# Two attention layers: the first layer's scores as stacked 128-row passes, its values through other PSUM banks

**Profiler page.** One profiled execution on the slowest core, in us unless ns is written; L12 is line 12 of the kernel. 1 busy time (PEld: TensorE's weight loads), 2 busy tenths in 40 slices (PEclk: granted clock), 3 DMA queues, 4 the chain that ended last, 5 costly groups with the idle time before them and its releaser, 6 DMA issues. The chain is left out here.

```text
span 3664.6 us, 66640 instructions
## 1 busy us (share of the span) xinstructions
PE 3475.9 (95%) x23680; PEld 2976.6 (81%) x23680; DVE 2141.9 (58%) x3559; ACT 1825.5 (50%) x3447; POOL 994.6 (27%) x852
## 2 busy tenths in 40 slices
PE   5999999999999899999999999989999999999999
PEld 3787787787788788778778778769898898988988
DVE  2487487487478568658748748753444434444442
ACT  2477377377477567657737737732121221212211
POOL 1235135144234324424414514511010111101100
PEclk8999999999999999999999999999999999999999
DMA  7321421422322322232142141121111211112101
GB/s 262 102 70 47 136 67 51 129 58 65 111 67 67 113 67 60 86 94 67 53 130 64 53 133 55 51 101 50 58 41 64 69 48 58 41 64 70 47 24 35
DMA packets 132882, 277.31 MB, mean 76 GB/s; under 512 B 19520, under 2 KB 85184, under 8 KB 130752
## 3 DMA queue, kind: packets, MB, share of 16 engines
q1 hardware_dynamic: 132544, 272.83, 23.7%
HBM read 193.09 MB, written 46.14 MB: 65 GB/s over the span
## 5 line engine op out<-in xcount | busy, mean ns | idle before, releaser
L1030 POOL TENSOR_SCALAR probs<-probs,inverse 128x1024 f32<-128x1024 f32 x512 | 574.4, 1122 | 1340.4 <-DVE inverse L957 1338.1
L859 ACT ACTIVATE probs<-slot,neg_max 128x1024 f32<-128x1024 f32 x512 | 570.4, 1114 | 404.5 <-DVE neg_max L951 404.5
L961 DVE TENSOR_TENSOR pt_lo<-turn,pt_hi 128x512 fp32r<-128x512 f32 x1024 | 700.8, 687 | 70.0 <-ACT pt_hi L867 56.1
L867 ACT ACTIVATE pt_hi<-turn 128x512 fp32r<-128x512 f32 x1024 | 609.8, 596 | 201.9 <-PE turn L755 199.7
L755 PE MATMUL turn<-tables,probs 128*128 128x128 f32 x4096 | 646.4, 280 | 38.2 <-DVE pt_lo L961 24.1
L755 PEld LDWEIGHTS turn<-tables,probs 128*128 128x128 f32 x4096 | 449.1, 140 | 234.5 <-issue 146.6
L951 DVE TENSOR_REDUCE neg_max<-slot 128x1 f32<-128x1024 f32 x512 | 624.4, 1220 | 25.2 <-PE slot L742 20.2
L771 PE MATMUL mix<-pt_hi,vt 128*128 128x256 f32 x2048 | 494.9, 323 | 13.0 <-DVE k_lo L928 10.4
L741 PE MATMUL slot<-k_hi,q_own 64*128 64x512 f32 x1024 | 453.4, 443 | 12.0 <-DVE probs L967 9.2
L742 PE MATMUL slot<-k_hi,q_other 64*128 64x512 f32 x1024 | 454.9, 444 | 0.0
L771 PE MATMUL mix<-pt_lo,vt 128*128 128x256 f32 x2048 | 409.8, 281 | 0.0
(11 more groups left out here) (139 smaller groups left out, 7257.4 us busy)
## 6 DMA issues: line engine op xcount, KB each, us to landing
x_in<-x SPq DMA_DIRECT2D x120, 512.0 KB, 4.2
w_qk<-w_split_dram SPq DMA_DIRECT2D x96, 512.0 KB, 3.7
w_vo<-w_split_dram SPq DMA_DIRECT2D x64, 512.0 KB, 4.9
q_other<-q_own SPq DMA_DIRECT2D x256, 128.0 KB, 2.4
probs<-x SPq DMA_DIRECT2D x32, 512.0 KB, 5.0
x<-probs SPq DMA_DIRECT2D x32, 512.0 KB, 6.1
y<-x SPq DMA_DIRECT2D x32, 512.0 KB, 4.3
out<-y SPq DMA_DIRECT2D x32, 512.0 KB, 3.0
```

The source lines that it names most:

```text
L859: nc.scalar.activation(probs[:, k, :], slot[:, r.slot(("S", i, e)), :], ACT.Exp, bias=neg_max[:, k:k + 1], accum_out=total[:, k:k + 1]).th ...
L867: nc.scalar.activation(pt_hi[:, a], turn[:, a % 2], ACT.Copy).then_inc(turn_hi, 1)
L961: nc.vector.tensor_tensor(pt_lo[:, a], turn[:, a % 2], f(pt_hi[:, a]), ALU.subtract).then_inc(turn_lo, 1)
L1030: nc.gpsimd.tensor_scalar(probs[:, k, :], probs[:, k, :], inverse[:, k:k + 1], 1.0, ALU.mult, ALU.mult).then_inc(probs_ready, 1)
```

**Timings so far.**

- median of three runs: 3672.24 us (3670.72 to 3673.39)
- the profiled execution's own time: 3666.43 us
- its span: 3664.6 us
- TensorE matmul busy (PE): 3475.9 us, 95%
- TensorE weight load busy (PEld): 2976.6 us, 81%
- VectorE busy (DVE): 2141.9 us, 58%
- ScalarE busy (ACT): 1825.5 us, 50%
- GpSimd busy (POOL): 994.6 us, 27%
- mean granted TensorE clock: 0.982 of full
- DMA: 277.31 MB in 132882 packets, q1 queue 23.7% of 16 engines

**Reference program.**

```python
n = group_norm(x)                                   # 32 groups
q, k, v = split(einsum('dc,bchw->bdhw', qkv_w, n))  # per head: 64 channels each
attn = softmax(q^T k / sqrt(512))                   # 1024 x 1024 per head
o = einsum('bnchw,...->...', attn, v)
x = out_w @ o + out_b + x
# second layer: one head of 512 channels, same form
```

**Modification.** Keys and queries of both heads of a pair are stored so that a score matmul has 128 rows. For each head, `k_both` has the high part of the keys in rows 0 to 63 and the low part in rows 64 to 127; `q_both` has the same part of the queries in both row halves, once for the high and once for the low part. Two passes of two column halves then make all four products (low-low included). ScalarE and VectorE write an item into a staging tile (`stage`), and four DMA transfers put its pieces in place; ScalarE writes the next item after they have landed. The turned key weights, with their stores at the start and their loads, go. The values are projected one 128-position tile at a time into the banks of the transposes and the mixes, ahead of and between the first four score blocks. All eight items of the next image's first pair are projected before that image starts. The output of a mix is split per 256 columns instead of 512.

```diff
-        q_own = sb("q_own", [P, 2, N], F32R)
-        q_other = sb("q_other", [P, 2, N], F32R)
-        k_hi = sb("k_hi", [P, 2, N], F32R)
-        k_lo = sb("k_lo", [P, 2, N], F32R)
+        q_both = sb("q_both", [P, 2, 2, N], F32R)
+        k_both = sb("k_both", [P, 2, 2, N], F32R)
+        stage = sb("stage", [P, 2, QU], F32R)
...
-        ring = Slots([], order(False), ("V", "S"), ("V", "GN", "OUT"))
+        ring = Slots([], order(False), ("S",), ("GN", "OUT"))
...
+        def v_bank(v):
+
+            return mix[:, v % 2] if v % 4 >= 2 else turn[:, v % 2].rearrange("p a n -> p (a n)")
...
-            def copy_q(b, g, n):
-
-                sp.wait_ge(proj_read, item_number(b, g, n) + 1)
-                for own, other in ((slice(0, HD), slice(HD, P)), (slice(HD, P), slice(0, HD))):
-                    sp.dma_start(f(q_other[own, :, cols_of(n)]), f(q_own[other, :, cols_of(n)])
-                                 ).then_inc(q_copied[n - Q], 16)
+            def copy_item(b, g, n):
+
+                rows = (slice(0, HD), slice(HD, P))
+                src = f(staged(b, g, n))
+                sp.wait_ge(proj_read, item_number(0 if b is None else b, g, n) + 1)
+                for e in range(2):
+                    for part in range(2):
+                        if n < Q:
+                            sp.dma_start(f(k_both[rows[part], g % 2, e, cols_of(n)]), src[rows[e], part]).then_inc(copied(0, g, n)[0], 16)
+                        else:
+                            sp.dma_start(f(q_both[rows[part], e, :, cols_of(n)]), src[rows[e]]).then_inc(copied(0, g, n)[0], 16)
...
                 def scores(s, e):
...
-                    own, other = (slice(HD, P), slice(0, HD)) if e else (slice(0, HD), slice(HD, P))
                     at = r.slot(("S", s, e))
-                    first, second = slot[:, at, 0:HALF], slot[:, at, HALF:2 * HALF]
-                    for n, (part, k) in enumerate(((0, k_hi), (0, k_lo), (1, k_hi))):
-                        nc.tensor.matmul(first, q_own[own, part, qs], k[own, g % 2, 0:HALF], start=(n == 0), stop=(n == 2))
-                        mm = nc.tensor.matmul(second, q_other[other, part, qs], k[other, g % 2, HALF:N],
-                                              start=(n == 0), stop=(n == 2))
+                    for part in range(2):
+                        for half in range(2):
+                            cols = slice(half * HALF, (half + 1) * HALF)
+                            mm = nc.tensor.matmul(slot[:, at, cols], q_both[:, e, part, qs], k_both[:, g % 2, e, cols],
+                                                  start=(part == 0), stop=(part == 1))
                     mm.then_inc(slot_full, 1)
...
-                for s in range(LAG):
-                    scores(s, 0)
+                project_v(0)
+                project_v(1)
+                scores(0, 0)
+                scores(0, 1)
+                project_v(2)
+                project_v(3)
+                project_v(4)
+                scores(1, 0)
+                scores(1, 1)
+                project_v(5)
+                project_v(6)
+                project_v(7)
...
             def item_hi(b, s, g, n):
...
+                if b is not None:
+                    act.wait_ge(*copied_last(b, g, n))
+                elif n >= TURNS:
+                    act.wait_ge(*copied(0, g, n - TURNS))
+                nc.scalar.activation(staged(b, g, n)[:, 0], mix[:, s % 2, QU:2 * QU], ACT.Copy,
+                                     scale=1.0 if n < Q else SCALE).then_inc(proj_hi, 1)
```

More of the change, by code:

```diff
@@ L31 @@
 CHUNKS = W_Q1
-W_K_TURNED = CHUNKS
 T_KBQ, T_QBK, T_BOTH, T_ONES = range(4)
@@ L478, in attend_heads @@
         mix = ctx.enter_context(nc.psum_tensor("mix", [P, 2, HALF], F32))
-        x_loaded = [sem("x_loaded0"), sem("x_loaded1")]
+        x_loaded = [sem(f"x_loaded{i}") for i in range(KT)]
         qk_loaded = [sem("wk_loaded"), sem("wq_loaded")]
-        q_copied = [sem(f"q_copied{i}") for i in range(QUARTERS)]
+        item_copied = [sem(f"item_copied{i}") for i in range(TURNS)]
         v_loaded = [sem(f"wv_loaded{i}") for i in range(4)]
@@ L526, in item_number @@
                 return item_number(b + 1, 0, n)
-            return b * ITEMS + ((AHEAD + LATER) if g == 0 else PER_PAIR).index(n) + len(PER_PAIR) * g
+            return b * ITEMS + PER_PAIR.index(n) + len(PER_PAIR) * g
         def items_until(b, s, last):
-            return b * ITEMS + len(AHEAD) + sum(len(items_at(i, last)) for i in range(s + 1))
+            return b * ITEMS + len(PER_PAIR) + sum(len(items_at(i, last)) for i in range(s + 1))
         def order(last):
@@ L536, in order @@
                 items.append(("S", s, 0))
+                items.append(("S", s, 1))
                 if s in (MEANS_AT, VARS_AT):
                     items.append(("GN", s))
[L539 to L541 removed]
             return items + [("OUT", m) for m in range(KT)]
[L544 removed]
+        ring = Slots([], order(False), ("S",), ("GN", "OUT"))
         ring_last = Slots([], order(True), ring.act_kinds, ring.dve_kinds, ring)
@@ L549, in cols_of, with x_tile, x_count, copied @@
             return slice(n % QUARTERS * QU, (n % QUARTERS + 1) * QU)
[L551 to L558, removed]
+        def v_bank(v):
+            return mix[:, v % 2] if v % 4 >= 2 else turn[:, v % 2].rearrange("p a n -> p (a n)")
+        def x_tile(ct, normed):
+            return x_in[:, ct % 2]
+        def x_count(b, normed):
+            return b * 32 + (32 if normed else 16)
+        def copied(b, g, n):
+            number = item_number(0, g, n)
+            return item_copied[number % TURNS], b * (COPIES * ITEMS // TURNS) + COPIES * (number // TURNS + 1)
+        def copied_last(b, g, n):
+            return copied(b, g, n - 1) if n > K else copied(b, g - 1, LATE)
+        def staged(b, g, n):
+            return pt_hi[:, n % TURNS] if b is None else stage
         def x1_tile(m):
@@ L600, in _, with item @@
                 load_vo(c, W_V, v_loaded)
[L601 to L606, removed]
+            for n in PER_PAIR:
+                copy_item(None, 0, n)
+                if n == K + 3:
+                    load_qk(K_SLOT, W_QK + 3)
+            load_qk(Q_SLOT, W_QK + 2)
             def body(b, last):
                 r = ring_last if last else ring
[L611 to L624, removed]
+                def item(g, n):
+                    copy_item(b, g, n)
+                    if n in (K + 3, LATE) and (g + 1 < PAIRS or not last):
+                        load_qk(K_SLOT if n < Q else Q_SLOT, W_QK + 2 * ((g + 1) % PAIRS) + (n < Q))
                 def residual(m):
@@ L637, in body @@
                     sp.wait_ge(norm.lo_done, b * KT + (KT - 1 + i))
[L638 to L672, removed]
+                    load_x(b, last, i, False)
+                sp.wait_ge(v_full, b * JT + JT)
+                for c in range(4):
+                    load_vo(c, W_O, o_loaded)
@@ new lines, in body @@
+                for s in range(STEPS + LAG):
+                    for g, n in items_at(s, last):
+                        item(g, n)
+                    if s == STATS_AT + 7:
+                        sp.wait_ge(norm.halves, b * (2 * KT) + (2 * KT + 2))
+                        load_x(b, last, 2, False)
+                    if s == STATS_AT + 11:
+                        sp.wait_ge(norm.halves, b * (2 * KT) + (2 * KT + 4))
+                        load_x(b, last, 3, False)
+                    if s == STATS_AT + 15:
+                        sp.wait_ge(norm.halves, b * (2 * KT) + (2 * KT + 6))
+                        load_x(b, last, 0, True)
+                    if s == STATS_AT + 16:
+                        sp.wait_ge(norm.halves, b * (2 * KT) + (2 * KT + 8))
+                        load_x(b, last, 1, True)
+                    if s in (NORM_AT + 1, NORM_AT + 2):
+                        sp.wait_ge(norm.lo_done, b * KT + (KT + s - NORM_AT))
+                        load_x(b, last, s - NORM_AT + 1, True)
@@ L673, in body @@
                 for m in range(KT):
                     residual(m)
+                if not last:
+                    for n in (Q + 1, Q + 2, LATE):
+                        item(PAIRS, n)
                 for m in range(KT):
@@ L694, in project @@
                 else:
-                    wait(pe, mix_read, b * STEPS + max(0, s - 3))
+                    wait(pe, mix_read, b * STEPS + min(STEPS, s - 3))
                     pe.wait_ge(proj_read, number)
[L697 to L700, removed]
+                    if s == LAG:
+                        pe.wait_ge(v_read, b * JT + JT)
+                if n in (K, Q):
+                    pe.wait_ge(qk_loaded[K_SLOT if n < Q else Q_SLOT], b * (16 * PAIRS) + 16 * (g + 1))
                 w = w_qk[:, K_SLOT if n < Q else Q_SLOT]
@@ L707, in project @@
                 mm.then_inc(proj_full, 1)
-            for n in AHEAD:
+            for n in PER_PAIR:
                 project(0, None, 0, n)
@@ L713, in body, with project_v @@
```

(217 more changed lines are left out.)

83 lines of the change are left out of this document (30 added, 53 removed).

**Forecast.** The prediction took TensorE's matmul issue rate to set the pace of the first layer's steps. From 3672 us it took 41 (scores), 20 (values) and 3 (start), giving 3608 us, between 3575 and 3652 us.

**Effect.** Faster: a run takes 1.6% less time than it did.

The kernel with the change took 3609.64 us (median of four runs, 3605.96 to 3614.20) against 3671.48 us for the kernel before (3665.77 to 3673.39). The ratio is 0.984, with a 95% interval of 0.9823 to 0.9856, so 53 to 65 us came off. The profiled execution of the kernel after is its slowest one, 3614.2 us, with a span of 3612.4 us; the two spans therefore differ by 52 us only.

A forecast was written before the change was run, and what follows sets the result against it.

The forecast's parts named there:

- Main cause, the scores: First layer's score blocks on TensorE: four 128-row matmuls save 0.08 us in each of 512 blocks, 41 us.
- The values: Value matmuls per image: TensorE's idle ahead of them, 29 us over eight images, shrinks by 20 us in the new order.
- The start: Program start: dropping the turned key weights saves a few us, counted as 3 us.
- The way to slower: Staging copies late at most items, ScalarE stalls, TensorE loses 0.5 us at 256 items: 128 us, 3736 us; slower 0.10.

**Why the prediction was right in its total, and wrong in two of its terms.**

The forecast was 3608 us and the measurement 3609.64 us. The main term was right, but that the total came out within 2 us is luck: by the traces the values missed by some 31 us one way, and the start by 17 us and the steps by 4 us the other way.

**Main cause, the scores (41 us forecast).** The prediction said that TensorE sets the pace of the steps of the first layer (a step makes the scores of one tile of 128 queries for two heads, two score blocks) and that, for one tile of queries and one head, four matmuls of 128 rows are shorter than three concurrent pairs of 64 rows. That is the main cause of the gain: the kernel before with nothing but this block replaced took 3626.25 against 3666.91 us, 41 us of the 62 us between the medians before and after. The 41 us rested on 0.08 us for each of 512 blocks. In the trace a block saves 0.12 us in an undisturbed step (6.94 instead of 7.18 us for two blocks), and per image 5.3 of 7.6 us arrive in that kernel, because steps around the next image's group statistics and normalisation took off less or nothing; in one of them VectorE is seen waiting for GpSimd. The factor was too small and the count too large, and that the product held is luck too.

The 0.12 us are more than the matmuls alone give (0.98 against 0.92 us for the block) because the transposes behind a block got faster too: 0.42 us from them to the next mix matmuls before, 0.35 us after. Two 64-row matmuls do run at once (lines 741 and 742 both start at 806.95 us). The Trainium skill, "TensorE: Matmul & The Clock Gate", section "The mechanism", says this of matmuls on different row groups; the trace agrees. What packing cost here was the change between packed and full-height matmuls. At each change the weight load started only with its matmul (802.63 for 802.64 us, 803.53 for 803.53 us), while between full-height matmuls it ran about 0.1 us ahead. The same section says that a weight load is pulled ahead when its row group does not conflict with the running matmuls or when it goes to the spare weight buffer; the trace shows the pull-ahead inside and outside the packed block and none at its two edges.

**The values (20 us forecast): the step that failed.** The values of an image are now computed ahead of its first scores, in other PSUM banks. The prediction took TensorE's idle time ahead of the value matmuls, 22.1 us in six images with exponentials as releaser, and gave most of it to the new order. That wait did go, but a wait for the value weights took its place: 28.4 us of idle ahead of values in the same stretch, 16.8 of it released by their load and 11.7 with no wait shown. The value weights share a tile with the output weights, and their last quarter cannot be issued before the output projection ends; at the boundary read it then took 8.8 us to land, where the kernel before needed 5.6 us and hid them behind the first scores. From the last mix of an image to the first transposes of the next, the seven boundaries took 421 us instead of 410 us in the traces, so the term was about 11 us of loss instead of 20 us of gain. With the output weights not loaded and the value weights kept, the boundaries took 380 us and the kernel 3573.35 us, 36 us less than the kernel after (medians of two occasions, between which the kernel before differed by 4.6 us). So the values in front can give a gain, and the reload of their weights consumed it. How much of the 36 us is owed to the order alone is not shown, since the kernel before was not run without these loads.

**The start (3 us forecast): mis-sized.** The prediction counted a few us for the turned key weights. Leaving out only these made the kernel before 15 us faster (3651.76 against 3666.91 us). Their stores, 256 KB each, took 10.2 us in the median, as long as the 2048 KB stores of the straight weights beside them (9.8 us); they held the buffer that ScalarE needed (it waited 19.9 us for them), and TensorE waited 14.9 us for the weights behind it, 4.7 us after the change and 2.7 us with the turned weights alone left out. Their reload cost some 4 us more ahead of the first keys. The start was not read in the trace before predicting. The Trainium skill, "DMA: Bandwidth & Descriptors", section "Why small descriptors are slow (HBM only)", says that transfers cut into small descriptors to or from HBM lose bandwidth; the turned stores are cut into rows of 64 floats, 256 bytes, and their times agree in direction. They shared the DMA engines with the larger transfers, with a share of 1.03 from 10 to 30 us, so what the short rows alone cost is not told apart.

**The way to slower (copies late, 128 us) did not happen.** The fear was that ScalarE, which may write an item of keys or queries only after the copies of the one before have landed, stalls in most steps. In 190 us of steady steps it never waited for a copy. It waited at image ends, up to 9.9 us at a time, around the output projection. These copies do stand ahead of the first two reloads of value weights on the issuing queue; what that alone cost stays open.

**Sum.** In the two traces the start gave 20 us (the weight load of the first transposes at 122.7 instead of 142.6 us), the steps 45 us (5.7 us in each of eight images), and the seven boundaries took about 11 us back: 54 us, against 3 + 41 + 20 = 64 us forecast. The last residual addition of the layer came 54.5 us earlier. The traced execution was the slowest of its kernel, and the medians differ by 62 us (53 to 65 by the interval). Shown by a run of its own are 41 us for the scores, 15 us for the turned weights and the 36 us for the loads of output and value weights, each to about 6 us. Of the 20 us at the start, 12.9 us came in the trace of the kernel before without the turned weights; no run separated the other 7.

Where the change gave back inside the steps is also visible. The matmuls of the group statistics moved behind the step's second score block, and the next block then has to wait for ScalarE's exponentials to free its slot. TensorE's timeline after the change:

```profile
1122.33 1.19 PE L730 MATMUL slot<-k_both,q_both 128*128 128x512 f32 x4 [1.30 <-ACT probs L870]
...
1131.02 1.19 PE L730 MATMUL slot<-k_both,q_both 128*128 128x512 f32 x4 [1.30 <-ACT probs L870]
```

This happens twice an image. The kernel before had no wait for ScalarE ahead of a score block; the first of the two steps grew from 7.33 to 8.69 us, the second was at 8.48 us before and is at 8.55 us now. No run separated it.

**What to carry to other kernels.**

Price a packed matmul block from the work ahead of it to the second group of matmuls behind it: at 0.227 us for a pass of 512 columns, three packed pairs would stream in only 3 x 0.227 = 0.68 us (an estimate from the spacing of the value matmuls), and yet four full-height matmuls beat them here by 0.12 us, because the edges of the packed block cost more than the fourth matmul. When work moves to the front of a stage, ask for every operand when it can land there; a wait that vanishes is a gain only if the next-latest operand is earlier, and here a weight reload ate all of it. Read the start of a program too: one wait of 14.9 us and two of 8.2 us together stood in its first 125 us.

**What the hardware showed that was not expected.**

- Where the image loop jumps back, TensorE stood idle for about 2 us ahead of the first value matmul with no wait that the profile shows (2.06 us at 1236.82 us of the kernel after; 12.4 us at five such places with the value weights kept and no loads). On entering the loop and behind it there is no such idle row: in the kernel without the loads the stretch from the last residual addition to the weight load of the first transposes took 25.0 us for the second and the last image, and 27.6 to 29.7 us for the five between. The kernel before has the same pattern, 30.7 and 30.5 us against 35.3 to 36.6 us. That the jump is the cause is not shown; no run was made without the loop.
- An idle stretch of 2.06 us in the kernel after was followed by matmuls 0.43 us apart (1.2 GHz), one of 2.38 us in the kernel without the loads by matmuls 0.23 us apart (2.4 GHz). The length of the one idle stretch did not settle the clock level.
- Issuing four stores of 256 KB in rows of 256 bytes occupied the DMA-issuing queue for 19.05 us at the start of the kernel before; the store of 2048 KB issued just ahead of them occupied it for 0.33 us.
